# Storing x2 and x3 in the order of the key tiles, one DMA per row tile, and earlier requests for the first adjacency rows of the second layer

## What was changed

x2 and x3 are stored so that the rows of DRAM stand in the order in which the key tiles want them: a chunk's store becomes four DMAs of 32 partitions, and so does every load of `y` (the old rows for the residual). A row tile is then one DMA of 128 partitions instead of four. In run 7 the row tiles are asked for one set (two pairs) earlier. The four first `adj` pieces of layer 1 are asked for at beats 20, 21, 23 and 25, with the first of them ahead of 16 tiles of x1, instead of all at beat 25.

```diff
--- before.py
+++ after.py
@@ -908,10 +909,21 @@
     XS_RING = 4
     HALF_BIG = QUARTERS * CT * QC
     adj_tiles, w1_rows, w2_rows, w3_rows = tiles_of(adj), tiles_of(W1), tiles_of(W2), tiles_of(W3)
-    old_rows = [x1, x2, x3]
     old_tiles = [tiles_of(x1), tiles_of(x2), tiles_of(x3)]
     new_tiles = [tiles_of(x2), tiles_of(x3), tiles_of(out)]
     stored = [x2_stored, x3_stored, out_stored]
+
+    def in_order(layer, c, k, t_first):
+
+        if layer == 0:
+            return t_first[:, c * CT + k, :]
+        rows = (x2, x3)[layer - 1].rearrange("(s k q j) d -> s k j q d", k=KEPT, q=SQUARES, j=SQUARE)
+        return rows[c, k]
+
+    def parts_of(layer):
+
+        return KEPT if layer < 2 else 1
+
     with ExitStack() as ctx:
         sp = Space(nc, ctx, "gl")
         first_use = ExitStack()
@@ -1115,13 +1127,16 @@
                 for part in range(2):
                     sync.dma_start(a_rows[:, part, :], a1[part * D:(part + 1) * D].rearrange("(o d) -> o d", o=1)
                                    .to_broadcast([P, D])).then_inc(weights_loaded, 16)
+                load_first_adj(sync, 0)
                 load_x(sync, 0, 16, 0)
+            if at == 21:
+                load_first_adj(sync, 1)
+            if at == 23:
+                load_first_adj(sync, 2)
             if at == 25:
-                load_first_adj(sync, 0)
                 sync.wait_ge(shared.turned, shared.turned_but_one)
                 load_x(sync, 16, 30, 1)
-                for n in range(1, QUARTERS):
-                    load_first_adj(sync, n)
+                load_first_adj(sync, 3)
                 for stored, blocks in zip(shared.block_stored, shared.blocks_stored):
                     sync.wait_ge(stored, blocks)
                 load_second_adj(sync, 0)
@@ -1152,19 +1167,18 @@
                 if layer == 0 and c == 0:
                     sync.wait_ge(turned1, 1)
                 elif c == 0:
-                    sync.wait_ge(stored[layer - 1], 16 * CHUNKS)
+                    sync.wait_ge(stored[layer - 1], 16 * KEPT * CHUNKS)
                 else:
-                    sync.wait_ge(stored[layer], 16 * c)
-                sync.dma_start(y[:], old_tiles[layer][:, c * CT:(c + 1) * CT, :]).then_inc(y_loaded, 16)
+                    sync.wait_ge(stored[layer], 16 * parts_of(layer) * c)
+                for k in range(KEPT):
+                    to = y[:, k, :] if layer == 0 else y[k * SQUARE:(k + 1) * SQUARE, :, :]
+                    sync.dma_start(to, in_order(layer, c, k, old_tiles[layer])).then_inc(y_loaded, 16)
 
             def load_row_tile(layer, m):
                 k = NT * (layer - 1) + m
                 wait(sync, rows_lo_ready, k - XS_RING + 1)
-                sync.wait_ge(stored[layer - 1], 16 * (m // CT + 1))
-                rows = old_rows[layer].rearrange("(s q k j) d -> s k q j d", q=SQUARES, k=KEPT, j=SQUARE)[m // KEPT, m % KEPT]
-                for q in range(SQUARES):
-                    sync.dma_start(xs[q * SQUARE:(q + 1) * SQUARE, k % XS_RING, :], rows[q])\
-                        .then_inc(xs_loaded[k % XS_RING], 16)
+                sync.wait_ge(stored[layer - 1], 16 * KEPT * (m // CT + 1))
+                sync.dma_start(xs[:, k % XS_RING, :], old_tiles[layer][:, m, :]).then_inc(xs_loaded[k % XS_RING], 16)
 
             sync.wait_ge(shared.aggregated, shared.quarters)
             sync.dma_start(w_in, w2_rows).then_inc(w_in_loaded, 16)
@@ -1206,7 +1220,7 @@
                         for m in range(28, 32):
                             load_row_tile(layer, m)
                     if r == CHUNKS - 1:
-                        for m in range(max(0, 4 * n - 4), min(24, 4 * n)):
+                        for m in range(4 * n, min(24, 4 * n + 4)):
                             load_row_tile(2, m)
                     if n == (SETS - 1 if r == CHUNKS - 1 else Y_LOAD):
                         load_y(layer, c)
@@ -1226,7 +1240,12 @@
             def store(C):
                 layer, c = C // CHUNKS, C % CHUNKS
                 pool.wait_ge(ln.norm_done, CT * (C + 1))
-                pool.dma_start(new_tiles[layer][:, c * CT:(c + 1) * CT, :], y[:]).then_inc(stored[layer], 16)
+                if layer == 2:
+                    pool.dma_start(new_tiles[layer][:, c * CT:(c + 1) * CT, :], y[:]).then_inc(stored[layer], 16)
+                else:
+                    for k in range(KEPT):
+                        pool.dma_start(in_order(layer + 1, c, k, None), y[k * SQUARE:(k + 1) * SQUARE, :, :])\
+                            .then_inc(stored[layer], 16)
 
             def degrees():
                 pool.wait_ge(row_steps, 3)
@@ -1478,7 +1497,7 @@
                 layer, m = k // NT + 1, k % NT
                 if k == 0:
                     act.wait_ge(degree_steps, 4 + 2 * SQUARES * KEPT)
-                act.wait_ge(xs_loaded[k % XS_RING], 16 * SQUARES * (k // XS_RING + 1))
+                act.wait_ge(xs_loaded[k % XS_RING], 16 * (k // XS_RING + 1))
                 if layer == 1:
                     act.wait_ge(turned1, PAIRS * (CHUNKS - 1))
                 else:
@@ -1652,7 +1671,7 @@
             def add_out(c):
 
                 dve.wait_ge(out_back, c + 1)
-                dve.wait_ge(y_loaded, 16 * (c + 1))
+                dve.wait_ge(y_loaded, 16 * KEPT * (c + 1))
                 dve.wait_ge(inv_ready, c + 1)
                 for t in range(CT):
                     last = dve.scalar_tensor_tensor(out=y[:, t, :], in0=out_bank1[c % 2][t // 2][:, t % 2 * D:(t % 2 + 1) * D],
@@ -1706,7 +1725,7 @@
             def add_old(layer, c):
 
                 C = CHUNKS * layer + c
-                dve.wait_ge(y_loaded, 16 * (C + 1))
+                dve.wait_ge(y_loaded, 16 * KEPT * (C + 1))
                 dve.wait_ge(relu_ready, CT * (C - CHUNKS + 1))
                 dve.tensor_tensor(y[:], y[:], relu[:], ALU.add).then_inc(y_ready, 1)
                 dve.wait_ge(y_ready, C + 1)
```

## What the kernel has to compute

```python
x = _layernorm(x + attention(x, adj, adj, Wqkv, bqkv, Wout, bout, graph_bias))  # 4 heads, scores + graph_bias*adj, masked where adj == 0
# layer 1 (a graph attention)
Wh = x @ W
e = leaky_relu(e_src[:, None] + e_dst[None, :], 0.2)          # e_src = Wh @ a[:256], e_dst = Wh @ a[256:]
e = where((adj > 0) | eye(N), e, -9e15)
x = _layernorm(x + softmax(e, axis=1) @ Wh)                    # -> x2 in the kernel
# layer 2
d = rowsum(adj) ** -0.5                                        # 0 where the row is empty
x = _layernorm(x + ((d[:, None] * adj * d[None, :]) @ x) @ W.T + b)     # -> x3
# layer 3
x = _layernorm(x + relu((d[:, None] * adj * d[None, :]) @ x @ W))       # -> out
```

## Baseline

| What | us |
|---|---|
| Median of three runs (3138.62 to 3140.7) | 3140.5 |
| The profiled execution's own time | 3139.6 |
| Span of its profile | 3137.9 |
| PE (TensorE matmul) busy | 3011.7 (96%) |
| DVE (VectorE) busy | 2101.2 (67%) |
| ACT (ScalarE) busy | 1896.6 (60%) |
| POOL (GpSimd) busy | 850.2 (27%) |

### One profiled run, no edit

One profiled execution on the slowest core, in us unless ns is written; L12 is line 12 of the kernel. 1 busy time (PEld: TensorE's weight loads), 2 busy tenths in 40 slices (PEclk: granted clock), 3 DMA queues, 4 the chain that ended last, 5 costly groups with the idle time before them and its releaser, 6 DMA issues.

```text
span 3137.9 us, 45405 instructions
## 1 busy us (share of the span) xinstructions
PE 3011.7 (96%) x16612; PEld 2177.2 (69%) x16612; DVE 2101.2 (67%) x3604; ACT 1896.6 (60%) x2705; POOL 850.2 (27%) x467
## 2 busy tenths in 40 slices
PE   8999999999999999999998999999989999699998
PEld 6677777777777777777775555555558888578886
DVE  6777777777777777777756977777435554465564
ACT  3677777777777777777774677777543333343332
POOL 2124431344223442234401455544400000000000
PEclk9999999999999999999999999999999999899999
DMA  6689999998999989898946333332279998689982
GB/s 185 142 172 184 185 197 170 173 185 182 194 166 176 185 188 185 167 178 187 193 86 258 119 128 141 121 140 102 55 169 213 215 203 197 151 192 217 209 197 55
DMA packets 722509, 530.50 MB, mean 169 GB/s; under 512 B 566640, under 2 KB 602480, under 8 KB 705904
## 3 DMA queue, kind: packets, MB, share of 16 engines
q1 hardware_dynamic: 679728, 440.55, 60.9%
q10 hardware_dynamic: 36288, 66.08, 11.6%
q0 software_dynamic: 6272, 20.98, 2.1%
HBM read 439.36 MB, written 88.08 MB: 168 GB/s over the span
## 4 chain that ended last, share of the span: by engine, by line
PE 80%; DVE 10%; DMA 3%; issue 3%; ACT 2%; SPq 2%; POOL 1%; DVEq 0%; POOLq 0%; ACTq 0%
PE at_score L529 15%; PE at_o L554 12%; PE gl_four L1356 11%; PE at_turn L541 11%; PE gl_quad L1406 7%; PE gl_quad L1407 7%; PE gl_quad L1408 7%; DVE at_probs L781 4%; PE gl_quad L1339 3%; PE at_mixed L563 2%; DMA gl_early<-x 2%; PE gl_four L1381 2%; DVE at_bias L747 2%; SPq L1166 1%; PE at_mixed L512 1%
## 5 line engine op out<-in xcount | busy, mean ns | idle before, releaser
L781 DVE CUSTOM_DVE_ANT_0 at_probs<-at_score,at_bias 128x1024 f32<-128x1024 f32 x509 | 621.2, 1220 | 387.0 <-PE at_score L529 383.9
L668 ACT ACTIVATE at_pT<-at_turn 128x1024 f32<-128x1024 f32 x512 | 521.2, 1019 | 276.4 <-PE at_turn L541 274.7
L529 PE MATMUL at_score<-at_kT,at_q 128*128 128x512 f32 x2036 | 610.9, 422 | 34.3 <-DVE at_maxima L781 34.3
L659 ACT ACTIVATE at_probs<-at_probs,at_minus_max 128x1024 f32<-128x1024 f32 x512 | 586.0, 1144 | 64.3 <-DVE at_minus_max L786 63.4
L455 POOL TENSOR_SCALAR at_masked<-at_bias 128x512 bf16<-128x512 f32 x240 | 482.6, 2032 | 444.0 <-DMA at_bias<-in_adj 344.7
L554 PE MATMUL at_o<-at_pT,at_values 128*64 128x256 f32 x4096 | 498.4, 386 | 0.0
L541 PE MATMUL at_turn<-all_ident,at_probs 128*128 128x128 f32 x4096 | 489.0, 273 | 0.0
L541 PEld LDWEIGHTS at_turn<-all_ident,at_probs 128*128 128x128 f32 x4096 | 462.4, 140 | 35.4 <-issue 1.5
L1356 PE MATMUL gl_four<-gl_early,gl_first_wh 128*128 128x512 f32 x1024 | 464.0, 596 | 12.1 <-ACT gl_early L1474 12.1
L529 PEld LDWEIGHTS at_score<-at_kT,at_q 128*128 128x128 f32 x2036 | 351.8, 189 | 152.5 <-DVE at_maxima L781 82.9
L1406 PE MATMUL gl_quad<-gl_split,gl_rows_hi 128*128 128x512 f32 x1024 | 407.1, 398 | 27.6 <-DVE gl_split L1687 27.6
(11 more groups left out here) (122 smaller groups left out, 2951.8 us busy)
## 6 DMA issues: line engine op xcount, KB each, us to landing
gl_units<-adjT SPq DMA_DIRECT2D x512, 256.0 KB, 8.4
at_bias<-in_adj SPq DMA_DIRECT2D x128, 512.0 KB, 6.5
at_probs<-in_adj SPq DMA_DIRECT2D x256, 256.0 KB, 5.1
adjT<-at_probs SPq DMA_DIRECT2D x1024, 64.0 KB, 4.5
gl_first_weights<-in_adj SPq DMA_DIRECT2D x32, 2048.0 KB, 8.2
at_values<-v_heads ACTq DMA_DIRECT2D x252, 256.0 KB, 4.8
gl_early<-x SPq DMA_DIRECT2D x24, 512.0 KB, 4.6
x<-gl_early POOLq DMA_DIRECT2D x16, 512.0 KB, 4.4
```

Source lines behind the costliest of these rows:

```text
L529: last = pe.matmul(place[:, at], q[:, q_place(h), part, t * P:(t + 1) * P], kT[:, h, col:col + BANK], start=part == 0, stop=part == 1)
L659: act.activation(part, part, ACT.Exp, bias=minus_max[:, k, t:t + 1], scale=1.0, accum_out=sums[:, k, t, pp:pp + 1]).then_inc(prob_ready, 1)
L668: act.activation(pT[:, j % PT_SLOTS, :], turn_bank[j % 2][:], ACT.Copy).then_inc(pT_ready, 1)
L781: dve.tensor_tensor_reduce(out=ring[:, place_in_ring(u, pp), t, :], in0=place[:], in1=bias[:, t, at], scale=SCALE, scalar=LOWEST, op0=ALU. ...
```

## Forecast, written ahead of the run

PE was taken to set the pace nearly everywhere, with the change acting at three places where it does not: 3140.5 - 26 - 9 - 4 = 3101.5 us. Predicted 3101 us, range 3084 to 3119 us.

## Timing with the edit

Change in run time: -1.3%.

The changed kernel takes 3098.62 us (median of four runs, 3097.71 to 3102.66) against 3140.6 us (four runs of the kernel before): a ratio of 0.9869, 95% interval 0.9852 to 0.9886, or some 42 us less. The profiled execution took 3097.71 us, with a span of 3096.0 us.

What follows compares the result with a forecast made beforehand.

Steps and rivals of the forecast that it cites:

- Run 7, the last run of layer 2: PE's 27.6 us wait for splits there: fewer issues and requests one set ahead give 26 us back.
- twenty DMA issues per set of row tiles and a landing behind them: In layer 2's last run, sixteen row-tile and four adjT DMAs, then a 4.29 us landing, space splits by 11.8 us.
- a loop near 6 us: In layer 2's last run, issue, landing and split per set, with eight issues instead of twenty and requests one set ahead.
- Layer 1's end: ScalarE waits for row tiles and PE for ScalarE, 12.1 us; fewer issues may give back 4 us.
- Attention's end: PE stands 10.6 us before the last at_mixed while VectorE waits for adj; earlier adj requests give 9 us back.
- should land some 12 us sooner: At the end of attention, adj 1 shares the transfers with about 6 MB instead of 8 MB and more.
- PE's own beats: At the end of attention, these bound PE once adj 1 lands sooner, leaving 9 us back.
- The costs off the path: Stores and y loads go from one DMA to four, off the path, with most of a run of slack.
- The landing that ends just before run 8: The wait for run 7's own last rows at the start of run 8 stays; no gain claimed.
- The way to slower: Adj pieces delay x1's tiles, PE stalls 10.6 us in attention's last beats, row tiles land late: 3147 us; slower 0.03.

## Review

### Why the prediction was right, and where it was right by luck

The prediction was 3101 us, 39.5 us less, and the kernel took 3098.62 us. Three places were forecast. One was right in size, though only half right in its reason; of the other two, one came out 9.8 us higher and one 6.6 us lower. That the errors cancel in the sum is luck.

**Run 7, the last run of layer 2: forecast 26 us, measured 26.2 us.** It is the main cause of the outcome: run 7 fell from 97.0 to 70.8 us, 19.4 us of it less idle time of PE and 6.8 us faster matmuls (granted clock 0.86 before, 0.95 after), while the seven runs before it took 327.0 us in both. The prediction put it down to twenty DMA issues per set of row tiles and a landing behind them, and named the lead of one set beside it. Taken apart, the lengths of layer 2 are:

| | four DMAs per row tile | one DMA per row tile |
|---|---|---|
| asked for as before | 424.0 us | 423.9 us |
| asked for one set ahead | 411.0 us | 397.8 us |

So neither part makes the gain: one DMA per tile without the lead is worth 0.1 us, the lead with four DMAs 13.0 us, and both 26.2 us (two traces with nothing changed in layer 2 are 1.5 us apart).

There were two limits, one behind the other. The first was the order of SyncE's queue. A set's rows were asked for only behind adjT's loads of the set before, which wait for that set's splits, and so each set had a whole landing in its loop: 12.0 us a set before, and still 11.6 us with one DMA per tile, with the queue still for most of it. The twenty issues did not even stand before the landing, as the prediction read it: that landing starts at 2698.55 us, after four issues of adjT and eight of the row tiles (from 2693.57 us), and the sixteen go on beside it to 2702.68 us. With the rows asked for one set ahead, the second limit shows, twenty issues at 0.46 us, with a period of 9.7 to 9.8 us as measured. With eight issues as well, the period averages 7.2 us, near the 5.5 us of a set's matmuls; the forecast was a loop near 6 us. What is left, read from the trace alone, is a third limit that the prediction did not have: a row tile is asked for only when a slot of its ring of four is free, for which SyncE waits 26.3 us around run 7 (0.3 us before), and landings of 5.7 and 5.9 us still stand in the chain. Reading the issues as the cause would have been wrong for a kernel that had cut the issues alone (with the lead taken out of the full change the kernel took 3126.2 us, 0.9947 of the kernel before instead of 0.9869).

**Layer 1's end: forecast 4 us, measured 13.8 us.** The mechanism (ScalarE waits for row tiles, PE for ScalarE) was right; the term was mis-sized. Layer 1 took 584.5 us before, 570.7 us after, and 583.3 us when each tile was asked for by four DMAs again with all else left in: it is the number of issues that counts here. The prediction had the row for it, PE's wait of 12.1 us for ScalarE, and took a third of it (4 us) without a reason. Cut to this end alone (2213 to 2333 us before), PE stood 11.8 us before the products and 3.2 us before the transposes, 15.0 us in all; after, 4.4 us are left. The other 3 us are matmuls at a higher clock: over layer 1, PE's busy time fell from 563.56 to 560.39 us, while the granted clock around this end rose from 0.94 (2213 to 2333 us) to 0.98 (2209 to 2315 us).

**Attention's end: forecast 9 us, measured 2.4 us in this pair of traces and 4.0 us over six.** The step that failed is "should land some 12 us sooner" for the second piece of adj. What the change takes from in front of it is one piece of 2 MB, and the DMA engines were moving 385 to 406 GB/s there: 2 MB is 5.2 to 5.4 us of that. The landings say the same. Before, 16 tiles of x1, adj 0, 14 tiles of x1 and adj 1 landed at 1654.8, 1661.2, 1666.4 and 1671.5 us, after, adj 0, 16 tiles of x1 and adj 1 at 1653.4, 1660.8 and 1665.9 us: one place earlier in a queue that serves them one after the other, about 5 us a place. Counted from beat 20's first request, the early requests alone brought it from 30.0 to 26.0 us. The prediction had the bytes right (6 MB instead of 8), but its 12 us are more than twice what 2 MB take at that rate. Its request went out 6.9 us sooner (the forecast was some 2 us), and the transfer took 1.3 us longer. Then VectorE needs its 15.3 us of row sums after the second piece (1671.55 to 1686.81 us before) as ever, so PE still waits 6.7 us for it where it waited 10.6 us; what bounds this place is still the stream of loads, not PE's own beats as forecast.

The profile gives the DMA engines a busy share of 1.05 and 1.03 in the two stretches with 385 and 406 GB/s: they were full. The Trainium skill, page "DMA: Bandwidth & Descriptors", section "Where 436 GB/s comes from", puts the ceiling of the SBUF ports at 435.2 GB/s, which the rates here come within 7 to 12% of. For loads from HBM that section of the Trainium skill takes about 358 GB/s per core as the limit; the rates here are above it, and the measurement decides.

**The costs off the path: right in the layers, not at the end.** The prediction put the stores and y loads in four DMAs at nothing. In layer 2 no cost shows: with the new order, the lead and four DMAs per tile, layer 2 took 409.4 us, with the lead alone and the old order 411.0 us. Layer 3 takes 368.70 us before and after. But the end after the last projection is 2.2 to 2.3 us longer in the three kernels with these stores and loads than in the three without, from a cause that stays open. The landing that ends just before run 8 in the chain of waits stays, as forecast: 9.32 us before, 9.71 us after.

The way to slower was priced at 3147 us, and the prediction doesn't say how: its terms, 3140.5 us and a stall of 10.6 us, make 3151 us, and 3147 us only if some 4 us are still gained elsewhere.

What stays open: whether the two limits of run 7 could both be passed with four DMAs per tile, by moving the adjT loads to another queue, wasn't tried, nor was a deeper ring of row tiles.

### What to carry to other kernels

When loads are issued by one engine in program order, look first for a request that stands behind one that must wait for the consumer: here such a loop held a whole landing in each round, and cutting the number of issues gained 0.1 us alone and 13.2 us once the request was moved ahead. Both parts were worth more together (26.2 us) than apart (13.1 us), so a change that gains nothing by itself may be the second of two limits; the period of the loop, read from the issuing queue and compared with the sum of its issues, tells which limit stands. And when a transfer is moved up in a full stream, estimate its gain as the bytes that no longer go before it, divided by the measured rate (here 5.2 to 5.4 us, and 4.0 us measured).

### What was not expected of the hardware

The same 128 KB of a row tile cost SyncE 1.85 us as four DMAs (0.42 us each, 0.46 us apart) and 0.46 us as one, while they took only 1.8 us (median) to land for one of the small ones near layer 1's end and 2.1 us for the big one. The Trainium skill, page "DMA: Bandwidth & Descriptors", section "Issuing engines are not separate DMA queues", calls the time to initiate a DMA "usually small relative to the DMA itself"; for the four DMAs of 32 KB here it isn't so, with 1.85 us of issuing against 1.8 us to land, and the measurement decides. The Trainium skill, same page, section "Rules for kernel authors", asks for one 128-partition transfer in place of two over halves of the partitions, because both run on the same DMA engines. For quarters of the partitions the runs agree with the advice: with one DMA per tile the kernel takes 0.9869 of the time before, with four 0.9943, though what they show is the time of issuing.

The end after the last projection is longer in the three kernels with the new stores than in the three with the old: 15.2, 15.2 and 15.3 us against 13.0, 13.0 and 13.0 us. The last store is the same in both, one DMA that lands 3.4 us after its issue; the extra 2.2 to 2.3 us lie behind its landing (some 3.6 us instead of 1.3 us to the end of the span). No run here shows the cause.
